# Opening loads ahead of the first relu, warm-ups on a tile of ones, and new orders for the first 15 steps

### What is the reference?

```python
w1, w2 = W1[ids0], W2[ids0]
h = relu(einsum('bsh,bha->bsa', x, w1) + b1[ids0])            # 512 -> 128
z = x + einsum('bsa,bah->bsh', h, w2) + b2[ids0]              # 128 -> 512
z = (z - mean(z)) * rsqrt(var(z) + 1e-5) * gamma[ids0] + beta[ids0]
x = x + z
x = x + einsum('bsd,bdh->bsh', x, W[ids1]) + b[ids1]          # 512 -> 512
```

### Which lines change?

ScalarE issues all its opening loads (column tiles 0 to 7, the ids, row tiles 4 and 5) before relu(0). The warm-ups multiply a tile of ones that VectorE sets as its first instruction, and number 6 ahead of the opening, 3 behind seed(0) and 1 behind seed(1) in place of 12 ahead of it; the wait for the identity moves to seed(0). seed(1) stands before up(0). The small activation that stood early on ScalarE (`load_table`) stands later. The lists of all five engines for the first 15 steps are in new orders. The diff, cut to its core:

```diff
+        busy = sb("busy", [P, P])
...
                 load_first_w1(3)
+                load_b1(0)
+                load_w2(0)
                 load_first_b2()
-                load_w2(0)
-                load_b1(0)
                 load_w(0)
+                load_cols(sp, nc.sync, 8)
                 load_w1(1)
-                load_cols(sp, nc.sync, 8)
+                load_gamma_beta(0)
+                load_b2(1)
+                load_w2(1)
                 load_cols(sp, nc.sync, 10)
-                load_gamma_beta(0)
-                load_w2(1)
+                load_cols(sp, nc.sync, 12)
+                load_rows(sp, nc.sync, 6)
                 load_w1(2)
-                load_rows(sp, nc.sync, 6)
...
                 load_first_cols(0)
                 load_first_cols(1)
-                load_ids()
                 load_first_cols(2)
                 load_first_cols(3)
-                load_table()
+                load_ids()
+                load_rows(act, nc.scalar, 4)
                 load_cols(act, nc.scalar, 4)
+                load_cols(act, nc.scalar, 6)
                 relu(0)
-                load_cols(act, nc.scalar, 6)
                 standard(0)
+                standard(1)
                 w_high(0, 0)
-                load_rows(act, nc.scalar, 4)
-                standard(1)
+                relu(1)
+                w_high(0, 1)
                 standard(2)
-                relu(1)
                 standard(3)
+                w_high(0, 2)
                 normalise(0)
                 normalise(1)
                 normalise(2)
                 normalise(3)
-                w_high(0, 1)
-                w1_high(2)
-                w_high(0, 2)
+                w_high(0, 3)
                 x1_high(0)
...
+            nc.vector.memset(busy[:], 1.0).then_inc(busy_done, 1)
             nc.vector.memset(eps[:], EPS).then_inc(eps_done, 1)
...
                 rstd_end(3)
+                add_rows(4)
                 mean_shift(3)
-                add_rows(4)
                 add_rows(5)
+                statistics(4)
+                statistics(5)
                 merge(0)
                 merge(1)
...
-                    nc.tensor.matmul(turn_ps[0][:, :P], ident[:], ident[:], start=True, stop=True)
+                    nc.tensor.matmul(turn_ps[0][:, :P], busy[:], busy[:], start=True, stop=True)
...
                 wait_cols(pe, k)
+                if k == 0:
+                    pe.wait_ge(ident_done, 1)
...
                 seed(0)
+                warm_up(3)
+                seed(1)
+                warm_up(1)
                 up(0)
                 up(1)
                 up(2)
                 up(3)
-                seed(1)
                 seed(2)
                 seed(3)
+                up(4)
                 down(0)
                 down(1)
-                up(4)
                 down(2)
                 down(3)
                 up(5)
                 up(6)
                 up(7)
                 up(8)
+                down(4)
+                down(5)
                 up(9)
-                down(4)
                 up(10)
-                down(5)
+                up(11)
                 turn(0)
                 turn(1)
...
-            pe.wait_ge(ident_done, 1)
-            warm_up(12)
+            pe.wait_ge(busy_done, 1)
+            warm_up(6)
             opening()
```

More of the change, by code:

```diff
@@ L157, in cond_resid_kernel @@
             sem(n) for n in ("w1hi_done", "w1lo_done", "w2hi_done", "w2lo_done", "diag_done", "whi_done", "wlo_done"))
-        ident_zero, ident_done, eps_done = (sem(n) for n in ("ident_zero", "ident_done", "eps_done"))
+        ident_zero, ident_done, eps_done, busy_done = (sem(n) for n in ("ident_zero", "ident_done", "eps_done", "busy_done"))
         def wait_cols(engine, i):
@@ L283, in opening @@
+                load_rows(sp, nc.sync, 6)
                 load_w1(2)
-                load_rows(sp, nc.sync, 6)
-                load_b(0)
+                load_rows(sp, nc.sync, 8)
                 load_b1(1)
[L287 to L291, removed]
                 load_cols(sp, nc.sync, 14)
                 load_cols(sp, nc.sync, 16)
+                load_b(0)
@@ L294, in opening @@
+                load_rows(sp, nc.sync, 10)
+                load_rows(sp, nc.sync, 12)
+                load_rows(sp, nc.sync, 14)
+                load_gamma_beta(1)
                 load_cols(sp, nc.sync, 18)
                 load_w(1)
+                load_b2(2)
+                load_w2(2)
+                load_rows(sp, nc.sync, 16)
                 load_b(1)
-                load_rows(sp, nc.sync, 12)
-                load_rows(sp, nc.sync, 14)
-                load_w1(3)
+                load_rows(sp, nc.sync, 18)
@@ L300, in opening @@
+                load_b1(2)
+                load_cols(sp, nc.sync, 20)
                 store(0)
-                load_b2(2)
-                load_rows(sp, nc.sync, 16)
                 store(1)
[L304 to L310, removed]
                 load_cols(sp, nc.sync, 22)
                 load_cols(sp, nc.sync, 24)
+                store(2)
@@ L313, in opening @@
+                store(3)
+                store(4)
+                load_gamma_beta(2)
                 load_rows(sp, nc.sync, 20)
-                store(4)
                 store(5)
                 store(6)
+                load_w1(3)
             def step(s):
@@ L452, in opening @@
                 normalise(3)
-                w_high(0, 1)
-                w1_high(2)
-                w_high(0, 2)
+                w_high(0, 3)
                 x1_high(0)
-                w_high(0, 3)
+                x1_high(1)
                 w2_high(1)
-                x1_high(1)
+                relu(2)
                 x1_high(2)
-                relu(2)
+                standard(4)
+                load_table()
                 x1_high(3)
-                standard(4)
                 h_high(2)
@@ L465, in opening @@
                 standard(5)
+                w1_high(2)
+                standard(6)
+                standard(7)
                 finish(0)
[L467 to L470, removed]
+                finish(1)
                 normalise(4)
                 normalise(5)
+                x_hi(16)
                 normalise(6)
+                standard(8)
                 normalise(7)
+                finish(2)
+                x1_high(4)
@@ L475, in opening @@
                 x_hi(17)
-                x_hi(18)
-                x_hi(19)
-                x1_high(4)
                 x1_high(5)
                 relu(3)
-                standard(8)
+                x_hi(18)
+                h_high(3)
                 standard(9)
-                finish(1)
-                h_high(3)
+                standard(10)
+                standard(11)
                 x1_high(6)
-                finish(2)
+                x_hi(19)
+                normalise(8)
                 w_high(1, 0)
-                standard(10)
+                w_high(1, 1)
@@ L489, in opening @@
                 x1_high(7)
-                standard(11)
                 finish(3)
[L492 to L495, removed]
                 normalise(9)
+                w2_high(2)
                 normalise(10)
                 normalise(11)
+                relu(4)
+                w_high(1, 2)
+                finish(4)
                 w_high(1, 3)
+                x_hi(20)
+                standard(12)
                 h_high(4)
-                standard(12)
@@ L502, in opening @@
-                finish(4)
+                x1_high(8)
                 finish(5)
-                x_hi(20)
-                x1_high(8)
-                x_hi(21)
[L507 to L511, removed]
+                standard(13)
+                x1_high(9)
+                finish(6)
+                x1_high(10)
+                x1_high(11)
+                normalise(12)
+                x_hi(21)
@@ L512, in opening @@
+                normalise(13)
                 standard(14)
-                normalise(12)
-                normalise(13)
             def step(s):
@@ L618, in opening @@
                 add_bias(0)
+                add_bias(1)
                 statistics(0)
+                statistics(1)
                 mean_variance(0)
-                add_bias(1)
-                statistics(1)
+                mean_variance(1)
                 add_bias(2)
                 add_bias(3)
-                mean_variance(1)
-                rstd_start(0)
                 statistics(2)
                 statistics(3)
+                rstd_start(0)
                 mean_variance(2)
+                mean_variance(3)
                 rstd_newton(0)
-                mean_variance(3)
+                rstd_end(0)
+                mean_shift(0)
                 rstd_start(1)
-                rstd_end(0)
                 rstd_start(2)
+                rstd_start(3)
                 rstd_newton(1)
-                mean_shift(0)
+                rstd_end(1)
                 rstd_newton(2)
```

(171 more changed lines are left out.)

### Where does the old version spend its time?

How to read it: one execution, slowest core, us unless ns; L and a number is a source line. 1 busy time by engine, 2 the same in 40 slices (tenths; PEclk the granted TensorE clock), 3 DMA queues, 4 the chain that set the end, 5 groups by cost and what they waited for, 6 DMA issues and landing times.

```text
span 309.6 us, 4831 instructions
## 1 busy us (share of the span) xinstructions
PE 302.4 (98%) x1424; PEld 244.1 (79%) x1424; DVE 224.8 (73%) x641; ACT 211.0 (68%) x381; POOL 220.9 (71%) x181
## 2 busy tenths in 40 slices
PE   7989999999999999999999999999999999999995
PEld 7535778788888888888888888888888888888884
DVE  0277999596968879596887969688795977889610
ACT  1149695957896859687596958968596874857431
POOL 0048999499699995999869995999959995631000
PEclk9999999999999999999999999999999999999999
DMA  6969968589976896868857897668867381111122
GB/s 215 346 245 323 318 236 269 163 254 285 271 164 198 252 296 182 234 198 233 264 187 202 227 325 223 137 196 266 286 189 207 125 284 36 68 69 71 68 102 102
DMA packets 40399, 64.34 MB, mean 208 GB/s; under 512 B 6068, under 2 KB 10164, under 8 KB 40372
## 3 DMA queue, kind: packets, MB, share of 16 engines
q1 hardware_dynamic: 38976, 61.41, 64.1%
q10 hardware_dynamic: 1396, 2.62, 2.5%
HBM read 47.24 MB, written 16.78 MB: 207 GB/s over the span
## 4 chain that ended last, share of the span: by engine, by line
PE 91%; DMA 4%; ACT 2%; DVE 1%; issue 1%; SPq 1%; ACTq 0%
PE out_ps L897 54%; PE h_ps L897 15%; PE down_ps L897 13%; PE turn_ps L965 9%; DMA xT<-x_cols 2%; DMA w<-w_all 2%; ACT y L411 1%; SPq L193 1%; DVE turn_ps L605 0%; DVE x1T_lo L612 0%; ACT out_sb L429 0%; ACT hT L393 0%; DVE y L561 0%; ACT w_hi L382 0%; PE out_ps L965 0%
## 5 line engine op out<-in xcount | busy, mean ns | idle before, releaser
L897 PE MATMUL out_ps<-x1T_hi,w_hi 128*128 128x512 f32 x256 | 100.6, 393 | 0.4 <-ACT out_sb L429 0.4
L897 PE MATMUL out_ps<-x1T_lo,w_hi 128*128 128x512 f32 x256 | 99.8, 390 | 0.0
L897 PE MATMUL out_ps<-x1T_hi,w_lo 128*128 128x512 f32 x256 | 99.7, 389 | 0.0
L798 POOL TENSOR_TENSOR xrow<-xrow,b_rows 128x512 f32<-128x512 f32 x60 | 77.3, 1297 | 3.7 <-DMA xrow<-x_rows 3.7
L420 ACT ACTIVATE x1T_hi<-turn_ps,gamma_beta 128x512 fp32r<-128x512 f32 x63 | 42.6, 689 | 40.7 <-DVE turn_ps L605 40.6
L803 POOL TENSOR_TENSOR xT_lo<-xT,xT_hi 128x512 fp32r<-128x512 f32 x48 | 62.1, 1295 | 5.8 <-ACT xT_hi L363 5.8
L605 DVE SCALAR_TENSOR_TENSOR turn_ps<-turn_ps,gamma_beta,xT 128x512 f32<-128x512 f32 x63 | 44.8, 752 | 28.5 <-PE turn_ps L965 27.7
L411 ACT ACTIVATE y<-y,shift,rstd 128x512 f32<-128x512 f32 x64 | 51.4, 816 | 19.3 <-DVE shift L596 18.7
L897 PEld LDWEIGHTS out_ps<-x1T_hi,w_hi 128*128 128x128 f32 x256 | 48.1, 188 | 10.8 <-ACT out_sb L429 0.7
L897 PEld LDWEIGHTS out_ps<-x1T_lo,w_hi 128*128 128x128 f32 x256 | 48.1, 188 | 10.1
L897 PEld LDWEIGHTS out_ps<-x1T_hi,w_lo 128*128 128x128 f32 x256 | 48.1, 188 | 10.0 <-issue 0.2
(11 more groups left out here) (53 smaller groups left out, 362.5 us busy)
## 6 DMA issues: line engine op xcount, KB each, us to landing
out_cols<-out_sb SPq DMA_DIRECT2D x64, 256.0 KB, 2.7
xrow<-x_rows SPq DMA_DIRECT2D x29, 512.0 KB, 6.4
xT<-x_cols SPq DMA_DIRECT2D x28, 512.0 KB, 6.3
w<-w_all SPq DMA_DIRECT2D x8, 1024.0 KB, 7.0
w<-w_all SPq DMA_DIRECT2D x15, 256.0 KB, 4.4
b_rows<-b_all SPq DMA_DIRECT2D x8, 256.0 KB, 7.5
xT<-x_cols ACTq DMA_DIRECT2D x4, 256.0 KB, 3.9
xT<-x_cols ACTq DMA_DIRECT2D x2, 512.0 KB, 6.7
```

The lines of the kernel that those rows point to most:

```text
L798: nc.gpsimd.tensor_tensor(xrow[:, i % XR, :], xrow[:, i % XR, :], b2_rows[:, m % 2, :], ALU.add).then_inc(rowbias_done, 1)
L897: mm = nc.tensor.matmul(out, lhsT, rhs, start=first and n == 0, stop=last and n == len(terms) - 1, skip_group_check=unchecked)
```

### What were the times without the change?

| what | value |
|---|---|
| time, median of 3 runs | 312.26 us (312.13 to 312.66) |
| time of the profiled execution | 311.37 us |
| span of the profiled execution | 309.6 us |
| TensorE busy | 302.4 us, 98% of the span |
| VectorE, GpSimd, ScalarE busy | 73%, 71%, 68% |
| waits of TensorE: for the identity, for w1, for column tiles, for a finished output | 1.5, 0.6, 1.3, 0.4 us |
| transfers from 8 to 14 us | 346 GB/s, share 1.05 |
| VectorE and GpSimd busy from 40 to 50 us | 9.61 and 9.73 us |

### What happened to the run time?

Run time went down by 0.61%.

The changed kernel took 310.77 us, median of 6 runs (309.87 to 311.36), against 312.34 (312.11 to 312.66) for the kernel before in the same comparison: ratio 0.9939, 95% interval 0.9917 to 0.9961. The profiled executions took 310.22 us after and 311.37 before, with spans of 308.4 and 309.6 us; the one before is 0.74 us faster than any of the six runs that it is compared with here, so the two traces differ by less than the medians.

The account below looks back on a forecast made before the run. TensorE, busy 98% of the span, bounds the kernel. Removing 1.27 and 0.44 us gives 1.7; about 1.25 remains at turn(0), most of it held: 311.0 us, with 309.8 to 312.4 holding it 8 times in 10.

Parts of the forecast that it names:

- The wait for the column tiles: At 19.18 us TensorE stands 1.27 us for column tiles 6 and 7; issued near 4 us, they remove it.
- seed(1) moved as forecast: Opening: seed(1) goes ahead of the first up-projection, so its four records, 0.44 us, leave TensorE's path.
- The transfers: Opening: two added loads, 1 MB, compete with w1's pieces, holding up(1) to up(3) by 2.9 us: 313.5 us; slower 0.13.
- The loss at turn(0): TensorE comes to turn(0) near 24.2 us, normalise(3) ends near 24.9; about 1.25 us of the gain remains.
- The rest of the opening: Densely packed on VectorE and GpSimd; expected to hold most of the 1.25 us remaining at turn(0).
- The warm-ups gain nothing: Start of the kernel: up(0) can't start before w1 lands at 7.53 us, so an earlier warm-up gains nothing.
- The clock risk: Opening: with fewer warm-ups and pauses between them, TensorE's clock might rise late; no size or separate chance given.

### Why was the prediction right?

**The total.** 311.0 us was predicted and 310.77 measured. The main cause is that the load of column tiles 6 and 7 no longer waits behind relu(0) on ScalarE. With that one load put back behind relu(0) the changed kernel took 312.53 us, 1.0008 times the kernel before (0.9988 to 1.0029), where the change has 0.9939. This shows that the gain hangs on the load; it doesn't show where each execution with the load put back loses its time. The one that was traced, its fastest (310.66 us), stood 1.30 us for these tiles and was only 0.5 us longer in span than the changed kernel's.

**The wait for the column tiles was rightly named, but read from one fast execution.** The prediction took 1.27 us, as the first trace of before showed. That execution took 311.37 us, less than any of the six runs before in the comparison (312.11 to 312.66). A second one of the same kernel, of 314.06 us, shows 2.30 us of waiting, and behind it four up-projections that took 5.40 us in place of 3.70 while the granted clock was down to 0.50 (1.2 GHz). So the wait varies, and the change removes it whole. Whether this is why the medians moved by 1.57 us, where the two first traces differ by 1.15, is not shown. The lost clock can't be the usual reason: in one comparison all 23 runs of the kernel before, from 311.35 to 313.53 us, had a mean granted clock of 0.998 or more; in another, one of 15, of 313.45 us, had 0.993. Nor do the early loads alone keep the clock: with them and b1 ahead of b2, but the old orders, two of eleven runs (313.15 and 314.53 us) showed 0.995. The six runs of the change lie at 0.999 or more. On the clock, the Trainium skill (TensorE: Matmul & The Clock Gate, "What's actually happening") calls half rate the default, released by activity; the trace agrees, with 0.50 behind the long wait and 1.00 again from 26 us on.

**seed(1) moved as forecast.** It ran at 5.59, in time in which TensorE waited for w1 anyway, and the seeds behind up(3) took 13.39 - 12.52 = 0.87 us in place of 12.59 - 11.28 = 1.31: the 0.44 us forecast. In the same place w1's delay took more than that.

**The transfers, named as the strongest way to slower, did cost.** The price given was up to 2.9 us (1 MB at 346 GB/s; the two loads of 512 KB are 1.05 MB, which gives 3.0); up(0) to up(3) took 12.52 - 7.57 = 4.95 us in place of 11.28 - 7.67 = 3.61, a loss of 1.34. The load of tiles 6 and 7 accounts for it: with that load alone put back behind relu(0), up(3) ended at 11.29 us, as in the kernel before (11.28), though the row tiles were still loaded early; in the four traces with it early, up(3) ended between 12.52 and 12.92; with both added loads held back until w1 had landed, it ended at 11.57. So the load that takes away the wait also delays w1. The forecast left this out of its likeliest sum, which is the term it missed. The Trainium skill (DMA: Bandwidth & Descriptors, "Queues, rings and completion order") says that each transfer engine takes turns between the queues with work. That fits: the pieces of w1 on SyncE's queue came later when ScalarE's queue held more. No run here shows the turns themselves.

**The loss at turn(0) did not come as told.** The prediction had TensorE wait there from 24.2 to 24.9 us for normalise(3). normalise(3) ended later than that, at 22.66 + 3.13 = 25.79, and TensorE came to turn(0) at 25.84, behind up(11) without a gap. The two move together: relu(1) waited 1.30 us for up(7), and from it ScalarE worked through to normalise(3) without a pause. With the added loads held back until w1 had landed, TensorE came to turn(0) at 25.00 and normalise(3) ended at 24.95, both 0.84 us earlier and again without a wait. The net gain at turn(0) was 0.31 us, not 1.25. The traces give it nearly whole: 1.27 for the column tiles and 0.44 for the seed, less 1.24 by which up(3) ended later and about 0.1 for relu(0), is 0.37.

**The rest of the opening gave more, where the forecast had it hold most of the gain.** Between 25 and 75 us the lead in the traces grew from 0.31 to 1.09 us, where the prediction expected it at best to hold. The 0.43 us wait near 60 us for a finished output is gone, and so are shorter gaps. That belongs to the new orders. From turn(0) to the first turn behind the opening the changed kernel took 48.08 us, and 48.12 with tiles 6 and 7 put back; the kernel before took 48.86, and 48.70 with the early loads and b1 ahead of b2 but the old orders (both less the 0.86 us of up(11), which there stands behind turn(0)).

**The parts do not work alone.** The early loads by themselves took 313.48 us against 312.25, because b1's 0.5 KB, issued behind the loads of w1, b2 and w2, landed at 14.33 us and held relu(0). With b1 and w2 issued ahead of b2 the same kernel took 311.20 us against 311.80, a gain that its interval (0.9978 to 1.0030) does not establish. So the early loads bring a gain clear of the noise only together with the new orders, SyncE's among them. Whether the changed kernel also needs b1's place was not measured.

**The warm-ups gain nothing,** as forecast: with the old 12 back the kernel took 310.41 us. up(0) waits for w1 either way. The clock risk that the prediction saw in fewer warm-ups did not show: a pair of seed(0)'s records, at 3.78, took 0.43 us, but one of seed(1)'s, at 5.59 and still ahead of up(0), took 0.22, as in the kernel before.

In short, the mechanism named was the right one, and that the total came within 0.3 us is in part luck, by terms that cancel. Left out was w1's delay, 1.34 us; the 0.45 us given back at turn(0) was not there; undersized was the gain behind 25 us, 0.8 us in the traces where nothing was forecast, and so was the wait itself, 1.27 us where a second execution showed 2.30 and a loss of clock behind it.

### What carries over to other kernels?

A load that an engine issues behind a wait of its own starts when that wait ends: look in the chain for a transfer issued just behind a computation that it doesn't need, and issue it earlier, but then check what else was using the queues at that time. Here the same load took away one wait and lengthened another. A small load that gates an engine is issued ahead of the large ones, however few bytes it has. And price a wait of TensorE from more than one execution: this one was 1.27 us in one and 2.30 us in another, where lost clock came on top.

### What was not expected of the hardware?

The clock: 1.27 and 1.30 us without work on TensorE, in the kernel before and in the changed kernel with tiles 6 and 7 put back, left the granted clock at 1.00 in their traces, while 2.30 us in the same place were followed, in one trace, by 0.72 and 0.50 in the next two stretches of 2 us, which cost 1.70 us over eight records. The first two, in the same view as above:

```profile
20.00:30.00 10.00, 10.00 (x33) 4.93 (x32) 6.76 (x21) 8.20 (x14) 6.78 (x6) 1.00 0.75 242
```

```profile
20.00:22.00 2.00, 2.00 (x6) 0.76 (x5) 0.67 (x5) 0.93 (x2) 0.00 (x0) 1.00 1.05 387
```

The size of a load says little on its latency in a busy stretch: 0.5 KB took 6.85 us from issue to landing, while the 512 KB of tiles 6 and 7 took 7.65 us in the kernel before. Issued ahead of b2 and w2, in the changed kernel, the 0.5 KB still took 7.3 us; what helped was the earlier issue, at 4.94 us in place of 7.48 with the early loads alone.

ScalarE's early activation had also placed its one table load in idle time. With it moved, the changed kernel loads tables twice, 1.28 us each:

```profile
12.32 1.28 ACT L394 ACT_TABLE_LOAD   x1 [12.32 <-DMA b<-b_cols]
```

This first one begins when b1 has landed and stands ahead of relu(0); it was covered by seeds and up(4) but for about 0.1 us.
